# A decoder block on one core: mask and linear bias in one tiled product, two heads in one mixing tile

### What does this kernel compute?

```python
logits = jnp.einsum('bihd,bjhd->bhij', q, k) * scale
rel = pos[None, :] - pos[:, None]
logits = logits + SLOPES[None, :, None, None] * rel[None, None, :, :]
causal = pos[:, None] >= pos[None, :]
logits = jnp.where(causal[None, None, :, :], logits, -jnp.inf)
attn = jax.nn.softmax(logits, axis=-1)
out = jnp.einsum('bhij,bjhd->bihd', attn, v).reshape(Bc, Tc, Dc)
...
scores = jnp.einsum('bhqd,bhkd->bhqk', q, k) * scale
scores = jnp.where(causal[None, None], scores, -jnp.inf)
probs = jax.nn.softmax(scores / TEMP, axis=-1) * gate
out = jnp.einsum('bhqk,bhkd->bhqd', probs, v)
```

### What was edited?

Before, the scores of one half got two ALiBi products (first attention only; 32 rows, 128 columns of output rows, bf16, 512 wide) and two causal products (128 rows). Now they get eight products of 64 rows and 32 columns, four for each bank: rows 0 to 31 of a tile carry the mask's part of 32 queries, rows 32 to 37 the bias in three bf16 parts. The mixing puts two heads in one tile of 32 output rows (channels of one in rows 0 to 15, of the other in 16 to 31) by accumulating two products, the second with its values read from 16 columns earlier; so a half of 8 heads fills 128 columns of one bank, where it filled 128 columns of both. The copy out is half as large, and two transposes bring the heads back, where there were four. The constants grow by 3,584 bf16 columns (0.92 MB), and their last part has a semaphore of its own. The digits of the order are new throughout; they are cut here.

```diff
--- before.py
+++ after.py
@@ -36,7 +36,8 @@
 ROWS = [("xm2", D), ("b1", D), ("b3", D), ("s2", D), ("eA", D), ("eB", D), ("tA", D), ("tB", D),
         ("v", D), ("ent", 2), ("ao", D), ("lo", D), ("fo", D), ("f1", FI)]
 
-CONST16 = [("ident", 128), ("causal", T), ("ones", 128), ("alibi_q", T), ("alibi_k", 4 * T), ("pick", 8), ("sel", 16 * 128)]
+CONST16 = [("ident", 128), ("ones", 128), ("pick", 8), ("bias_q", T), ("causal_q", T), ("bias_k0", 16 * T), ("bias_k1", 16 * T),
+           ("sel", 16 * 128)]
 CONST32 = [("ident", 128), ("head", 4), ("iota", NE), ("iota_up", NE), ("origin", D), ("pair", 2), ("ones", 2)]
 
 
@@ -93,36 +94,36 @@
...
@@ -166,7 +167,7 @@
         pool_order = semaphores("pool_order", SLOTS)
         x_loaded, ctx_loaded, out_free = (semaphores(name, SLOTS) for name in ("x_loaded", "ctx_loaded", "out_free"))
         w_loaded = semaphores("w_loaded", 6)
-        const_loaded = semaphores("const_loaded", 3)
+        const_loaded = semaphores("const_loaded", 4)
         rows_loaded = stack.enter_context(nc.semaphore("rows_loaded"))
         cleared = stack.enter_context(nc.semaphore("cleared"))
         vv_clear = stack.enter_context(nc.semaphore("vv_clear"))
@@ -249,16 +250,17 @@
             sp.dma_start(K32[:, :], c32).then_inc(const_loaded[0], 16)
             sp.dma_start(W[0][:, :], wts[0]).then_inc(w_loaded[0], 16)
             load(1, x_loaded, x_in, x)
-            sp.dma_start(K16[:, 0:ccol["sel"].start], c16[:, 0:ccol["sel"].start]).then_inc(const_loaded[1], 16)
+            sp.dma_start(K16[:, 0:ccol["bias_k1"].start], c16[:, 0:ccol["bias_k1"].start]).then_inc(const_loaded[1], 16)
             load(2, x_loaded, x_in, x)
             load(3, x_loaded, x_in, x)
+            sp.dma_start(K16[:, ccol["bias_k1"]], c16[:, ccol["bias_k1"]]).then_inc(const_loaded[2], 16)
             sp.dma_start(W[1][:, :], wts[1]).then_inc(w_loaded[1], 16)
             for n in range(SLOTS):
                 load(n, ctx_loaded, ctx_in, ctx)
             for p in range(3):
                 sp.dma_start(raw[32 * p:32 * p + 32, :], rows).then_inc(rows_loaded, 16)
             sp.dma_start(W[2][:, :], wts[2]).then_inc(w_loaded[2], 16)
-            sp.dma_start(K16[:, ccol["sel"]], c16[:, ccol["sel"]]).then_inc(const_loaded[2], 16)
+            sp.dma_start(K16[:, ccol["sel"]], c16[:, ccol["sel"]]).then_inc(const_loaded[3], 16)
             for i in (4, 3, 5):
                 sp.dma_start(W[i][:, :], wts[i]).then_inc(w_loaded[i], 16)
 
@@ -391,8 +393,7 @@
 
                 def o_raw(a, half):
                     act.wait_ge(ev[f"mixed{a}"][s], nth(n, f"mixed{a}", half))
-                    act.activation(oraw[s][:, 256 * half:256 * half + 256].rearrange("p (i t) -> p i t", i=2),
-                                   banks[s][:, :].rearrange("p (i t) -> p i t", i=2)[:, :, 0:T], ACT.Copy)\
+                    act.activation(oraw[s][:, T * half:T * half + T], b[s][0][:, 0:T], ACT.Copy)\
                         .then_inc(ev[f"oraw{a}"][s], 1)
 
                 def attend(a, keys, scale):
@@ -577,7 +578,7 @@
                 def o_norm(a):
 
                     dve.wait_ge(ev[f"oflip{a}"][s], nth(n, f"oflip{a}", 0))
-                    o4 = b[s][0].rearrange("p (h d) -> p h d", d=VW)
+                    o4 = b[s][0][:, 0:2 * T].rearrange("p (h d) -> p h d", d=VW // 2)
                     link(dve.reciprocal(rsum[s][:, :], o4[:, :, HD]))
                     dve.tensor_tensor(o[s][:, :].rearrange("p (h d) -> p h d", d=HD), o4[:, :, 0:HD],
                                       rsum[s][:, :].unsqueeze(2).to_broadcast([128, H, HD]), ALU.mult)\
@@ -756,9 +757,10 @@
                     pe.wait_ge(semaphore, count)
 
             arrivals = {
-                "x0.flip": lambda: arrived((const_loaded[0], 16)), "a0.scores0": lambda: arrived((const_loaded[1], 16)), "a0.proj": lambda: arrived((w_loaded[0], 16)),
+                "x0.flip": lambda: arrived((const_loaded[0], 16)), "a0.scores0": lambda: arrived((const_loaded[1], 16)),
+                "a0.scores1": lambda: arrived((const_loaded[2], 16)), "a0.proj": lambda: arrived((w_loaded[0], 16)),
                 "a1.kv": lambda: arrived((w_loaded[1], 16)), "a1.out": lambda: arrived((parts_ready, 1)),
-                "e.gate": lambda: arrived((w_loaded[2], 16), (parts_ready, 2), (cleared, 9 + SLOTS), (const_loaded[2], 16)),
+                "e.gate": lambda: arrived((w_loaded[2], 16), (parts_ready, 2), (cleared, 9 + SLOTS), (const_loaded[3], 16)),
                 "l.k": lambda: arrived((w_loaded[4], 16)), "a2.proj": lambda: arrived((w_loaded[3], 16), (parts_ready, 3)),
                 "f.route": lambda: arrived((w_loaded[5], 16)),
             }
@@ -814,14 +816,14 @@
                         rows_ = slice(64 * half + 32 * i, 64 * half + 32 * i + 32)
                         last = pe.matmul(b[s][i][:, 0:4 * keys], qq[s][rows_, :], kx[s][rows_, 0:4 * keys],
                                          start=True, stop=(a == 1))
-                    if a == 0:
-                        for i in range(2):
-                            rows_ = slice(64 * half + 32 * i, 64 * half + 32 * i + 32)
-                            pe.matmul(b[s][i], k16("alibi_q")[rows_, :], k16("alibi_k")[rows_, :], start=False, stop=False)
                     if a != 1:
-                        for i in range(2):
-                            last = pe.matmul(b[s][i], k16("ident"),
-                                             k16("causal").unsqueeze(1).to_broadcast([128, 4, T]), start=False, stop=True)
+                        stationary = k16("bias_q" if a == 0 else "causal_q")
+                        for c in range(4):
+                            for i in range(2):
+                                rows_ = slice(64 * i, 64 * i + 64)
+                                last = pe.matmul(b[s][i][32 * c:32 * c + 32, :], stationary[rows_, 32 * c:32 * c + 32],
+                                                 k16(f"bias_k{half}")[rows_, 4 * T * c:4 * T * c + 4 * T],
+                                                 start=False, stop=True)
                     last.then_inc(ev[f"scores{a}"][s], 1)
 
                 def flip_scores(a, keys, half):
@@ -835,16 +837,17 @@
                 def mix(a, keys, half):
 
                     pe.wait_ge(ev[f"probs{a}"][s], nth(n, f"probs{a}", half))
-                    for i in range(2):
+                    for r in range(2):
                         for j in range(4):
-                            h = 8 * half + 4 * i + j
-                            last = pe.matmul(b[s][i][VW * j:VW * j + VW, 0:T], vv[s][0:keys, VW * h:VW * h + VW],
-                                             probs[s][0:keys, T * (4 * i + j):T * (4 * i + j) + T], start=True, stop=True)
+                            h = 8 * half + 2 * j + r
+                            last = pe.matmul(b[s][0][VW * j:VW * j + VW, 0:T],
+                                             vv[s][0:keys, VW * h - VW // 2 * r:VW * h - VW // 2 * r + VW],
+                                             probs[s][0:keys, T * (2 * j + r):T * (2 * j + r) + T], start=(r == 0), stop=(r == 1))
                     last.then_inc(ev[f"mixed{a}"][s], 1)
 
                 def o_back(a):
                     pe.wait_ge(ev[f"oraw{a}"][s], nth(n, f"oraw{a}", 1))
-                    for i in range(4):
+                    for i in range(2):
                         last = pe.transpose(b[s][0][:, 128 * i:128 * i + 128], oraw[s][:, T * i:T * i + T], ident)
                     last.then_inc(ev[f"oflip{a}"][s], 1)
 
@@ -1072,20 +1075,26 @@
     c32 = np.zeros((128, n32), np.float32)
     p = np.arange(128)
     c16[:, ccol["ident"]] = np.eye(128)
-    c16[:, ccol["causal"]] = np.where(p[:, None] >= np.arange(T)[None, :], 0.0, NEG)
+    causal = np.where(p[:, None] >= np.arange(T)[None, :], 0.0, NEG).reshape(4, 32, 1, T)
     slopes = (2.0 ** (-0.5 * (np.arange(H) + 1))).astype(np.float32)
     by_key = (slopes[:, None] * np.arange(T, dtype=np.float32)[None, :]).reshape(-1)
 
     unscale = np.float32(HD ** 0.5)
     c16[[0, 32, 64], ccol["ones"]] = 1.0
-    alibi_q, alibi_k = c16[:, ccol["alibi_q"]], c16[:, ccol["alibi_k"]]
+    bias_q = np.zeros((2, 64, 4, 32), np.float32)
+    bias_k = np.zeros((2, 2, 64, 4, 4, T), np.float32)
+    for c in range(4):
+        bias_q[:, 0:32, c] = np.eye(32)
+        bias_k[:, :, 0:32, c] = causal[c]
+    c16[:, ccol["causal_q"]] = bias_q.reshape(128, T)
     for q, (a, s) in enumerate(zip(_bf16_parts(by_key * unscale), _bf16_parts(np.repeat(slopes, T) * unscale))):
-        for i in range(4):
-            at = 32 * i + 2 * q
-            alibi_q[at] = 1.0
-            alibi_q[at + 1] = -np.arange(T)
-            alibi_k[at] = a[4 * T * i:4 * T * i + 4 * T]
-            alibi_k[at + 1] = s[4 * T * i:4 * T * i + 4 * T]
+        bias_q[:, 32 + 2 * q] = 1.0
+        bias_q[:, 33 + 2 * q] = -np.arange(T).reshape(4, 32)
+        bias_k[:, :, 32 + 2 * q] = a.reshape(2, 2, 1, 4, T)
```

(41 more changed lines are left out.)

### What does the profiler show before the change?

One profiled execution on the slowest core, in us unless ns is written; L12 is line 12 of the kernel. 1 busy time (PEld: TensorE's weight loads), 2 busy tenths in 40 slices (PEclk: granted clock), 3 DMA queues, 4 the chain that ended last, 5 costly groups with the idle time before them and its releaser, 6 DMA issues.

```text
span 1025.2 us, 21129 instructions
## 1 busy us (share of the span) xinstructions
PE 967.7 (94%) x8688; PEld 782.5 (76%) x8688; DVE 692.2 (68%) x1992; ACT 413.8 (40%) x836; POOL 302.0 (29%) x580
## 2 busy tenths in 40 slices
PE   6999898999999999899999999899999989989997
PEld 3568884799766897589966699558995669946996
DVE  5886887664477688866367677776636766887642
ACT  2447304433345732443334561343333455143331
POOL 4112153103611226121541113611063112451125
PEclk9999999999999999999999999899999999999999
DMA  6300000000000000000000000000000000000000
GB/s 188 152 7 2 2 3 6 2 1 1 11 7 6 2 1 6 3 2 1 4 9 9 4 2 2 8 1 2 1 7 7 1 1 2 2 1 2 2 2 11
DMA packets 7712, 12.29 MB, mean 12 GB/s; under 512 B 2272, under 2 KB 6496, under 8 KB 7136
## 3 DMA queue, kind: packets, MB, share of 16 engines
q1 hardware_dynamic: 7616, 10.95, 3.3%
HBM read 9.89 MB, written 1.05 MB: 11 GB/s over the span
## 4 chain that ended last, share of the span: by engine, by line
PE 76%; DVE 10%; POOL 6%; ACT 5%; issue 2%; POOLq 0%; DVEq 0%; ACTq 0%
PE banks L832 10%; PE banks L815 8%; PE banks L945 6%; PE banks L906 5%; PE banks L990 4%; PE banks L841 4%; PE banks L875 4%; PE banks L980 3%; PE banks L954 3%; PE banks L1023 3%; PE banks L823 3%; PE banks L968 3%; DVE big L573 3%; DVE top L572 3%; PE banks L937 3%
## 5 line engine op out<-in xcount | busy, mean ns | idle before, releaser
L572 DVE TENSOR_REDUCE top<-banks 128x8 f32<-128x960 f32 (+1 forms) x128 | 151.8, 1186 | 90.8 <-PE banks L823 40.4
L311 POOL TENSOR_TENSOR rstd<-mean_var,powers 128x1 f32<-128x1 f32 x128 | 24.6, 192 | 510.7 <-DVE mean_var L547 510.6
L389 ACT ACTIVATE big<-banks 120x1024 f32<-120x1024 f32 (+1 forms) x128 | 130.2, 1022 | 107.4 <-PE banks L832 106.9
L573 DVE TENSOR_TENSOR big<-banks,top 128x960 f32<-128x960 f32 (+1 forms) x128 | 152.5, 1191 | 4.4
L832 PE MATMUL banks<-const,big 128*120 128x128 f32 (+1 forms) x1024 | 135.8, 277 | 3.9 <-DVE big L573 3.3
L832 PEld LDWEIGHTS banks<-const,big 128*120 128x120 f32 (+1 forms) x1024 | 114.6, 141 | 17.6 <-DVE big L573 9.9
L815 PE MATMUL banks<-extra,q_heads 32*128 32x512 f32 (+1 forms) x384 | 105.6, 642 | 5.5 <-ACT v_ones L383 2.3
L312 POOL TENSOR_TENSOR rstd<-rstd,powers 128x1 f32<-128x1 f32 x128 | 73.1, 571 | 10.0
L906 PEld LDWEIGHTS banks<-xT,weights 128*128 128x128 f32 x512 | 68.5, 195 | 2.2
L906 PE MATMUL banks<-xT,weights 128*128 128x128 f32 x512 | 68.5, 278 | 0.0
L841 PE MATMUL banks<-big,v_ones 128*32 128x128 f32 (+1 forms) x1536 | 60.8, 278 | 8.2 <-ACT big L389 8.0
(11 more groups left out here) (189 smaller groups left out, 1823.1 us busy)
## 6 DMA issues: line engine op xcount, KB each, us to landing
weights<-weights_dram SPq DMA_DIRECT2D x1, 2048.0 KB, 16.5
weights<-weights_dram SPq DMA_DIRECT2D x1, 1801.0 KB, 10.7
weights<-weights_dram SPq DMA_DIRECT2D x1, 1410.0 KB, 19.6
x_in<-x_dram SPq DMA_DIRECT2D x16, 64.0 KB, 1.9
out_dram<-xl SPq DMA_DIRECT2D x16, 64.0 KB, 1.5
raw_rows<-rows_dram SPq DMA_DIRECT2D x3, 256.2 KB, 5.7
ctx_in<-ctx_dram SPq DMA_DIRECT2D x16, 45.5 KB
const<-c_dram SPq DMA_DIRECT2D x1, 512.0 KB, 11.5
```

Of the source, the lines that this page charges most:

```text
L389: act.activation(probs[s][0:keys, :], banks[s][0:keys, :], ACT.Exp, scale=scale)\
L572: link(dve.tensor_reduce(largest, sc, AX.X, ALU.max))
L573: dve.tensor_tensor(shifted[s][:, 0:8 * keys].rearrange("p (i j t) -> p i j t", i=2, j=4), sc, largest.unsqueeze(3).to_broadcast([128, 2, ...
```

### How fast was the old version?

| | |
|---|---|
| time before, median of 3 | 1029.66 us (1027.06 to 1030.0) |
| the profiled execution, time and span | 1027.05 us, 1025.2 us |
| TensorE matmul busy | 967.7 us, 94% of the span |
| VectorE busy | 692.2 us, 68% |
| ScalarE busy | 413.8 us, 40% |
| GpSimd busy | 302.0 us, 29% |
| mean granted TensorE clock | 0.984 of full speed |
| TensorE busy in the first 35 us | 25.06 us |
| moved by DMA in the first slice of 40 | 188 GB/s |
| chain that ended last | PE 76%, DVE 10%, POOL 6%, ACT 5%, issue 2% |

### What was predicted before the run?

TensorE was taken as the bound, busy 94% of the span. 32 us from mask and bias plus 15 us from transposes made 47 us, discounted to about 40 us arriving: 990 us, range 976 to 1007 us.

### What happened to the run time?

New time over old: 0.967, so faster.

The changed kernel takes 993.06 us (median of 4 runs, 991.54 to 996.78), the kernel before 1028.36 us beside it. The ratio is 0.967, with a 95% interval of 0.9639 to 0.9701: about 34 us less. (The ratios here are estimated over all runs, so they can differ a little from the ratio of two medians.)

A forecast was written before the change was run, and what follows sets the result against it.

The forecast's parts named there:

- TensorE is the bound: Every stretch where the change acts: TensorE busy 94% of the span, the other engines with slack, so spared TensorE work counts.
- The new order was put down as a small loss: Order of steps: fits one profile or another less well; with other engines' waits, a few microseconds more lost.
- The stage of mask and bias would give 32 us: 64 causal and ALiBi stages: 52.5 us of TensorE now, 20 us with eight small products each, 32 us saved.
- eight issues of 39 ns: New mask and bias stage: if column and row tiles overlap together, eight tiles cost 0.32 us, 64 of them 20 us.
- The eight tiles run side by side: Mask and bias products: four column tiles overlap in the mixing, two row tiles in the wide scores; both assumed to hold together.
- tiles that overlap in one direction only: Rival for the mask and bias stage: 0.43 us or more each, 7 to 10 us of gain lost, about 1000 us.
- eight products in a row: Rival for the mask and bias stage: 0.21 us each, 1.7 us in all, near 1085 us; slower at all given 0.04.
- The transposes give 15 us: Transposes of the mixed heads: half of them go, 15 us of 30.3 us of TensorE.
- The constants cost 2 to 4 us at the start: Start of kernel: some 0.9 MB more constants, 0.4 MB before the first scores, about 2 to 4 us later at 188 GB/s.
- 47 us for the products: Less TensorE work in all: 32 us from the mask and bias stage and 15 us from the transposes.
- the other engines' waits: Whole kernel: these show more when TensorE has less to do; with the less fitting order, a few microseconds more lost.

### Why was the prediction right?

The forecast was 990 us with a range of 976 to 1007 us, and faster at 0.93; 993.06 us was measured. The total holds, and in part by luck: two errors of opposite sign met in it. The main cause of the 34 us is the new products together with the new order of steps: the order alone gives 11 us, and with it the products give 23 us, where with the old order they give 12 us.

**TensorE is the bound, and less work for it is less time: right, on a condition that the forecast missed.** TensorE went from 967.7 to 935.7 us busy, the span from 1025.2 to 989.8 us. But with both new products and the old order, the kernel took 1016.38 us against 1027.36 us of the kernel before (ratio 0.9882). With the new order and the old products it took 1016.11 us (0.9896). Each is worth about 11 to 12 us alone; together they are worth 34 us (0.967). Some 11 us are there only when both are (9 to 10 us at equal clock: between runs with nearly the same mean granted clock of TensorE, which differs from run to run). Either change of the products alone, on the old order, gives 2 to 3 us (0.9978 for mask and bias, 0.9971 for the mixing), or an estimated 8 and 5 us at equal clock.

**The new order was put down as a small loss: wrong, and the step that failed.** The forecast subtracted "a few microseconds" because the new order might fit less well. The order alone took the kernel before from 1027.36 to 1016.11 us. Each engine goes through its steps in a fixed order, so when a step gets shorter, TensorE can reach its next one sooner and find the input not made. The waits bear this out: the new products took TensorE's unbusy time from 57.5 to 64.1 us on the old order, and from 51.8 to 54.1 us on the new one. That is some 4 us of the surplus of about 10 us. With the old order the same products were also 21 us longer busy, an estimated 10 us of it through a lower clock in that execution. At the clock of the changed kernel the old order still had spans of 1012.5 to 1015.3 us against 989.8 us.

**The stage of mask and bias would give 32 us: too much, and the term that was mis-sized.** It was taken as the group's busy time (52.5 us before) less eight issues of 39 ns, 64 times (20 us). So a busy time was compared with a time from start to start. The forecast's own rows had the stage at 0.76 us from start to start in the first attention, and the causal pair, all that the fourth sublayer has, at 0.44 us: 38 us over 64 stages, which would have left 18 us. From the start of the scores to the start of the group behind the stage, a first-attention occurrence went from 1.72 to 1.40 us and one of the fourth sublayer from 1.50 to 1.40 us. Thirty-two of each give 13 us, and over the whole timeline the scores and the stage together went from 108.8 to 93.6 us, 15 us. With the new order kept and only the old mask and bias products put back, the kernel was 16 us slower than the changed one, about 12 us at equal clock. The busy time failed because the last product of a group is still busy while the next group already streams. Before, that tail was in the ALiBi group and in the causal group; both were counted as if TensorE would be free in their stead. Besides, the new products start 0.1 us later behind the scores than the ALiBi products did.

**The eight tiles run side by side: right, and the 0.32 us by luck.** Eight products of 0.39 us each fill 0.41 us, so all start within 0.02 us, and the next group starts 0.34 us behind their start. The forecast had 0.32 us from eight issues of 39 ns one behind the other; no such issues are seen. Two 128x128 products of the same width take 0.44 us, 0.22 us each, so 0.34 us is one such product and 0.12 us more, about the 0.1 us that a change of the tiles costs elsewhere in this kernel (an estimate). The rivals, tiles that overlap in one direction only (about 1000 us) and eight products in a row (1085 us), are ruled out by these figures.

**The transposes give 15 us: a little too much.** The group's busy time fell from 30.3 to 18.3 us, its time from start to start from 26 to 13 us. With the new order and the new mask products kept, and the mixing, the copy and the four transposes of before put back, the kernel was 13 us slower than the changed one, 9 to 10 us at equal clock.

**The constants cost 2 to 4 us at the start: too much.** The first scores of the kernel start at 12.22 us, where they started at 11.50 us before, and TensorE is busy for 9.88 us of the first 20 us, where it was busy for 10.63 us: less than 1 us.

In sum, the order alone is worth 11 us, and with it in place the products are worth another 23 us (0.967 / 0.9896), 34 us together. The forecast had 47 us for the products and took 7 us off for the start, the other engines' waits and the order. The products were set 24 us too high and the rest 18 us too low, and that these nearly cancel is luck.

### What carries over to other kernels?

Price a group of products from the start of the group ahead to the start of the group behind, not by its busy time: here the two gave 15 and 26 us for the same stage, and putting it back cost 16 us (about 12 us at equal clock). In a kernel whose engines walk fixed orders, work taken off the bottleneck may have to be paid for with a new order before it shows: run the order alone and the work alone, since here both savings together were worth 12 us on the old order and 23 us on the new. Read the granted clock of every run before two medians a few microseconds apart are compared: by medians the two savings, alone, were worth 1 us and less on the old order, at equal clock 5 and 8 us.

### What was not expected of the hardware?

The time of one and the same kernel follows the granted clock from run to run. The kernel before had spans of 1019.7 us at a mean clock of 0.993, 1022.7 us at 0.989 and 1028.7 us at 0.981. So its runs spread over 9 us, nearly as much as the order alone is worth. Read at nearly equal clock, the parts stand clearer:

| kernel | mean clock | spans, us | at 0.983, estimate, us |
|---|---|---|---|
| before | 0.983 | 1027.0 to 1028.2 | 1027 |
| old order, mixing alone | 0.983 | 1021.4 to 1023.2 | 1022 |
| old order, mask and bias alone | 0.985 | 1018.2 | 1020 |
| old order, both products | 0.982 to 0.983 | 1012.5 to 1015.3 | 1013 |
| new order alone | 0.982 | 1013.5 to 1013.9 | 1013 |
| new order and mixing | 0.980 | 1004.2 | 1002 |
| new order, mask and bias | 0.981 | 1000.2 | 999 |
| changed kernel | 0.983 | 989.7 to 989.8 | 990 |

The last column is an estimate from all runs of the eight kernels: lines with one common slope, 0.8 us of span for 0.001 of mean clock, from which a run lies 0.8 us off as a rule. The new order with the mixing had no run above 0.980, and with mask and bias none above 0.981, so their values are carried on along the line.

So read, the mixing is worth 5 us with the old order, mask and bias 8 us, and both 14 us, near their sum. The order alone is worth 14 us. With the new order the mixing alone is worth 11 us and mask and bias 14 us; taken out of the changed kernel they are worth 9 and 12 us. All together are worth 37 to 38 us. The surplus of 9 to 10 us for order and products together remains, and both products have a part in it. What goes is the picture of the medians, in which either product alone was worth next to nothing on the old order: ten runs with mask and bias alone had 0.975 to 0.987 (median 0.979), where the kernel before beside them had mostly 0.986 and more. So some of that gain may go back through the clock. Whether an edit lowers the clock, or the runs happened to fall so, and why the clock falls in one run of a kernel and not in another, stays open. That the spans follow the clock is shown; that the clock alone sets them is argued.
